# Half of the slices of x on ScalarE's DMA queue

## What was changed

SyncE issues slices 0 and 2 of x, and ScalarE, at the head of its program, slices 1 and 3 on its own queue. Semaphores, addresses and sizes stay as they were.

```diff
@@ SyncE @@
-            for k in range(KD):
+            for k in range(0, KD, 2):
                 sp.dma_start(x_raw[:, k, :], x_cols[k, :, :]).then_inc(x_loaded[k], 16)
             load_w(0)
             sp.dma_start(cos_sin[:, :, :], rope).then_inc(rope_loaded, 16)
@@ ScalarE @@
+            for k in range(1, KD, 2):
+                act.dma_start(x_raw[:, k, :], x_cols[k, :, :]).then_inc(x_loaded[k], 16)
             for k in range(KD):
                 split_x(k)
             split_w(SPLITS[-1][0])
```

## The program it belongs to

```python
q = _rope((x @ wq).reshape(B, S, 32, 128), pos)
k = _rope((x @ wk).reshape(B, S, 8, 128), pos)
v = (x @ wv).reshape(B, S, 8, 128)
allowed = (j <= i) & (j > i - 128)
attn = softmax(where(allowed, q·k * sm_scale, min))
x = _layernorm(x + (attn·v) @ wo)
g = silu(lora(x, w1, a1, b1)) * lora(x, w3, a3, b3)
x = _layernorm(x + lora(g, w2, a2, b2))
```

## Where the time went without the edit

| what | value |
|---|---|
| median of 3 runs | 241.89 us (241.18 to 242.06) |
| the profiled execution's own time | 241.73 us |
| its span on the slowest core (5) | 240.0 us (all cores: 238.9 to 240.0) |
| busy share of TensorE, VectorE, ScalarE, GpSimd | 97%, 77%, 63%, 51% |
| DMA, mean over the span | 147 GB/s |
| slices of x: issue to landing, shortest, median, longest | 3.9, 6.6, 8.2 us |
| mean granted TensorE clock, core 5 | 0.996 |

### One profiled run, no edit

How to read it: one execution, slowest core, us unless ns; L and a number is a source line. 1 busy time by engine, 2 the same in 40 slices (tenths; PEclk the granted TensorE clock), 3 DMA queues, 4 the chain that set the end, 5 groups by cost and what they waited for, 6 DMA issues and landing times.

```text
span 240.0 us, 4285 instructions; the slowest of 8 cores (238.9 to 240.0 us)
## 1 busy us (share of the span) xinstructions
PE 231.9 (97%) x1529; PEld 210.4 (88%) x1529; DVE 185.0 (77%) x282; ACT 151.3 (63%) x328; POOL 123.2 (51%) x126
## 2 busy tenths in 40 slices
PE   6999999999999999999999999999999999999990
PEld 2899899998998989999989999988779989999980
DVE  1568798889989989978989887858586568588664
ACT  3466877786597496595875857647624446666442
POOL 0037988899589859965987749533300000000003
PEclk9999999999999999999999999999999999999998
DMA  6999257153454825526345400199941237860002
GB/s 152 287 274 277 99 189 210 42 179 87 132 171 135 211 54 179 175 95 204 115 159 167 156 28 4 42 310 279 301 153 28 83 92 259 212 250 4 1 0 87
DMA packets 12117, 35.30 MB, mean 147 GB/s; under 512 B 1472, under 2 KB 1856, under 8 KB 12096
## 3 DMA queue, kind: packets, MB, share of 16 engines
q1 hardware_dynamic: 11952, 34.90, 47.9%
q10 hardware_dynamic: 144, 0.13, 0.2%
HBM read 34.50 MB, written 0.52 MB: 146 GB/s over the span
## 4 chain that ended last, share of the span: by engine, by line
PE 89%; DVE 4%; ACT 3%; DMA 2%; issue 0%; ACTq 0%
PE ps_proj L433 11%; PE ps_proj L434 11%; PE ps_proj L435 11%; PE ps_outs L433 7%; PE ps_scores L543 7%; PE ps_outs L434 7%; PE ps_outs L435 7%; PE ps_pt L553 3%; PE ps_proj L519 3%; PE ps_o L435 3%; PE ps_o L434 3%; PE ps_o L433 3%; PE ps_scores L433 2%; PE ps_scores L434 2%; PE ps_scores L435 2%; DMA x_raw<-x_cols 2%
## 5 line engine op out<-in xcount | busy, mean ns | idle before, releaser
L1027 DVE TENSOR_TENSOR w_lo<-w_raw,w_hi 128x1024 fp32r<-128x1024 f32 (+1 forms) x51 | 72.5, 1432 | 6.9 <-ACT w_hi L789 6.7
L789 ACT ACTIVATE w_hi<-w_raw 128x1024 fp32r<-128x1024 f32 (+2 forms) x56 | 51.4, 942 | 4.7 <-DMA w_raw<-weights 4.4
L954 POOL TENSOR_TENSOR swapped<-swapped,cos_sin 128x512 f32<-128x512 f32 (+1 forms) x24 | 29.9, 1248 | 36.2 <-ACT swapped L810 36.2
L824 ACT ACTIVATE probs<-ps_scores,neg_max 128x128 f32<-128x128 f32 x64 | 22.7, 367 | 24.4 <-DVE neg_max L1096 24.3
L433 PE MATMUL ps_proj<-x_hi,w_hi 128*128 128x256 f32 (+1 forms) x120 | 36.2, 301 | 0.0
L434 PE MATMUL ps_proj<-x_lo,w_hi 128*128 128x256 f32 (+1 forms) x120 | 34.8, 290 | 0.0
L435 PE MATMUL ps_proj<-x_hi,w_lo 128*128 128x256 f32 (+1 forms) x120 | 34.7, 289 | 0.0
L980 POOL TENSOR_SCALAR_AFFINE_SELECT masked<-pt_hi 128x512 fp32r<-128x512 f32 x32 | 26.4, 847 | 12.5 <-ACT pt_hi L831 12.5
L988 POOL TENSOR_TENSOR rstd<-var_eps,minus_half 128x1 f32<-128x1 f32 x3 | 1.7, 556 | 60.2 <-DVE var_eps L1134 60.2
L970 POOL TENSOR_TENSOR q_rot<-by_cos,swapped 128x512 f32<-128x512 f32 x16 | 30.7, 1920 | 2.4 <-DVE by_cos L1073 0.3
L433 PE MATMUL ps_outs<-w_hi,o_hi 128*128 128x512 f32 x62 | 24.7, 398 | 0.3 <-DVE o_lo L1027 0.3
(11 more groups left out here) (205 smaller groups left out, 620.1 us busy)
## 6 DMA issues: line engine op xcount, KB each, us to landing
w_raw<-weights SPq DMA_DIRECT2D x41, 512.0 KB, 4.4
w_raw<-weights SPq DMA_DIRECT2D x12, 256.0 KB, 4.0
w_raw_more<-weights SPq DMA_DIRECT2D x5, 512.0 KB, 8.2
w_raw_more<-weights SPq DMA_DIRECT2D x7, 320.0 KB, 4.5
x_raw<-x_cols SPq DMA_DIRECT2D x4, 384.0 KB, 6.6
w_raw<-weights SPq DMA_DIRECT2D x4, 320.0 KB, 8.3
w_raw_more<-weights SPq DMA_DIRECT2D x3, 256.0 KB, 5.8
rows<-x_rows SPq DMA_DIRECT2D x1, 512.0 KB, 4.5
```

Source lines behind the costliest of these rows:

```text
L789: act.activation(w_hi[:, split_slot(chunk), 0:wide], raw_of(chunk, slice(0, wide)), ACT.Copy).then_inc(w_hi_done, 1)
L824: e = act.activation(place, merged_row, ACT.Exp, bias=neg_max[:, s:s + 1], accum_out=sums[:, s:s + 1])
L954: pool.tensor_tensor(part, part, table, ALU.mult).then_inc(by_sin_done, 1)
L1027: dve.tensor_tensor(out_, full, hi, ALU.subtract).then_inc(done, 1)
```

## Forecast, written ahead of the run

The prediction took the start of TensorE's work in the opening, waiting on slice 0, to bound the kernel. Slice 0's 0.5 us delay gave 241.9 + 0.5 = 242.4 us, range 241.2 to 244.2 us.

## On the chip

The edit cost 1.6% of the run time.

| what | before | after |
|---|---|---|
| median of 4 runs each | 241.64 us (241.18 to 242.06) | 245.63 us (244.92 to 246.18) |
| ratio after to before, 95% interval | | 1.0159 (1.0136 to 1.0181) |
| span of the slowest core in the profile | 240.0 us (core 5) | 243.5 us (core 6) |
| spans of all cores | 238.9 to 240.0 us | 238.6 to 243.5 us |
| busy TensorE on the slowest core | 231.9 us | 232.8 us |

A forecast was written before the change was run, and what follows sets the result against it.

The forecast's parts named there:

- TensorE waits for slice 0 and has 2.1 us to spare for slice 1: Opening: slice 1's high part is ready at 8.04 us, 2.1 us before TensorE wants it; only slice 0's landing matters.
- the second queue shares the engines' rate and doesn't add to it: Opening transfers: engines already fully busy at 387 GB/s between 3 and 4 us, so two queues split that rate.
- slice 0 loses 0.5 us, at most 1.0 us: Slice 0's landing: 0.5 us later if half of slice 1's 393 KB goes ahead of its end, 1.0 us if all.
- a table load first would keep ScalarE's transfers back by a microsecond: ScalarE's start: if its 1.28 us table load came first, its transfers start over a microsecond late and slice 0 loses little.
- a later start gives a part back: TensorE's opening: if its rate still doubles near 9.5 us, fewer matmuls run at the slow rate; no size given.
- worst case: Opening: doubling put off by 2 to 3 us loses another 1 to 1.5 us; with the full microsecond, 244.2 us.
- the loss is one number for the kernel: Whole kernel: one loss of 0.5 us added to 241.9 us, with no separate figures for the cores.

## Review

### Why the prediction was wrong

The main cause of the slowdown is that the first slice of x lands late: in the profiles on the slowest core 6.55 us after its issue instead of 3.92 us. Where only slice 0 was put behind slice 1, on one queue and with no second one, the ratio was 1.014 (1.0075 to 1.0204) against the change's 1.0159. The direction and the mechanism of the late landing were seen; the price was put at 0.5 us and was 4.0 us by the medians (241.64 to 245.63 us).

- **That TensorE waits for slice 0 and has 2.1 us to spare for slice 1: held.** The landing of the others bought nothing. When only the last slice, the least urgent, was put at the head of the second queue, the kernel still took 244.79 us against 241.05 us.
- **That the second queue shares the engines' rate and doesn't add to it: held.** Both queues' first slices landed 6.6 and 6.7 us after their issue. Over all eight cores the stretch from 2.0 to 7.4 us had 1.24 MB a core with one queue and 1.25 MB with two.
- **That slice 0 loses 0.5 us, at most 1.0 us, the bytes ahead of it divided by 387 GB/s: this is the step that failed.** The rate was that of the best microsecond of the opening. Until slice 0 had landed, the slowest core moved 0.67 MB at a mean of 247 GB/s before and 1.06 MB at 196 GB/s after. The further 0.39 MB at 247 GB/s are 1.6 us, and 1.06 MB at 196 instead of 247 GB/s another 1.1 us, together 2.7 us, where slice 0 came 2.6 us later. The low 196 GB/s is that core's own: cores 1, 3, 4 and 7 had 253 to 269 GB/s in the same stretch. The share was wrong too: not half of a slice went with slice 0, but all of slice 1, and parts of slices 2 and 3; on the average of the cores 0.60 MB had passed by its landing before, and 1.09 MB after. A better number stood in the trace before, in the rows that tell when ScalarE started on each slice: 4.73 us for slice 0 and 7.20 us for slice 1 on the slowest core, 4.28 and 6.61 us on the average. Slice 0 sharing with slice 1 lands about when slice 1 did, 2.3 to 2.5 us later, and after the change it started at 6.72 us on the average.
- **That a table load first would keep ScalarE's transfers back by a microsecond: didn't happen.** ScalarE issued both at 0.79 us and loaded its table behind them, 1.28 us from 1.71 us on.
- **That a later start gives a part back, since TensorE's rate doubles at its own time: true on some cores, and the contrary on the slowest.** Before, the slowest core (5) doubled its rate at 9.5 us, 3.9 us after its first matmul on slice 0; after, the slowest (6) did so near 14.3 us, 6 us after it. This cost 0.9 us more: 3.53 us later at the projections, of which 2.63 us at the first matmul. On cores 3, 4 and 7 the matmuls were quick from the first on slice 0, and the stretch to the projections took 0.5 to 1.7 us less than before. On the average of the cores that stretch was 8.6 us in both kernels. The prediction had the slow rate as its worst case, with 1 to 1.5 us, and reached only 244.2 us with it because the late landing stood there with 1.0 us. With 16 fillers instead of 8 ahead of slice 0 and both queues as changed the kernel took 242.75 us, ratio 1.007. That win back of more than half of the loss is in part what the kernel before itself lost to the slow rate: on its slowest core 1.8 of the 2.7 us that the slow rate cost after the change.
- **That the loss is one number for the kernel: it isn't.** The time is that of the slowest of 8 cores. On the average of the cores the span rose by 2.0 us, from 239.3 to 241.3 us; three cores stayed where they had been (238.6 to 239.6 us) and the slowest rose by 3.5 us. What delays the cores unequally is paid for at its worst: in each pair of neighbouring cores one started slice 0 1.1 to 2.0 us after the other, where it had been 0.6 to 1.0 us.

Three things stay open. The 64 KB identity matrix sent at the head of the second queue made the kernel 0.9% slower (ratio 1.0087) and slice 0 start 0.56 us later on the average; but on the slowest core of its profile the time went to a late transfer of weights, with a wait of 1.63 us, so what the small transfer does was not isolated. The same transfer sent behind slice 0 showed no cost (ratio 1.0004, 0.9956 to 1.0052). Why one core of each pair moved about a fifth fewer bytes than the other in the same stretch is not known; on the average two queues moved as much as one. And how much 16 fillers would bring the kernel before was not run.

### What to carry to other kernels

Where the first transfer is what the kernel waits for, nothing else of size should be in flight with it: here one further transfer of 393 KB beside or ahead of it cost 1.4 to 1.6%. A second queue doesn't add bandwidth to full engines, it takes away the order in which the transfers finish. The price of two transfers side by side is better taken from the landing time of the second one in the trace (here 2.3 to 2.5 us, measured 2.4 us on the average) than from its bytes over the best rate in a window. And where a compute engine has a slow rate ahead of a quick one, look at how long the slow one lasts on every core: here it lasted no longer on the average, and longer on the core that set the time.

### What the runs showed of the hardware

- TensorE's rate doubled at times that differed by core and weren't tied to the program: the first quick matmul stands at 5.3 to 9.5 us before, and at 6.2 to 14.3 us after. The same matmul of 384 columns takes 0.32 us below it, which is 1.2 GHz for a column a cycle, and 0.17 to 0.18 us above it, near 2.4 GHz. The profile's granted clock reads 1.00 in these stretches at both rates, so in an opening the durations must be read. The Trainium skill, page "TensorE: Matmul & The Clock Gate", section "What's actually happening", tells of these two levels and that recent activity decides between them; the run with 16 fillers agrees, with the quick rate on all 8 cores from their first matmul on slice 0.
- The length of the wait ahead of slice 0 doesn't tell the rate behind it by itself. After the change, the first matmuls were quick behind an idle time of 1.1 to 2.1 us (cores 3, 4 and 7) and slow, for 3.1 to 6.0 us, behind 2.4 to 3.4 us. But with slice 0 second on one queue they were slow behind 1.5 us (core 2) and quick behind 2.3 us (core 0), and before the change core 5 was slow for 3.9 us behind 0.5 us.
- Two neighbouring cores didn't load at the same speed in the opening. After the change, from 2.0 to 7.4 us, one core of each pair (0 and 1, 2 and 3, 4 and 5, 6 and 7) moved 1.06 to 1.15 MB and the other 1.37 to 1.45 MB; with 16 fillers it was 1.18 to 1.24 against 1.40 to 1.48 MB (with core 1 now the slower of its pair), and with slice 3 alone on the second queue 1.20 to 1.22 against 1.45 to 1.47 MB.
- A transfer issued late on a quiet queue didn't overtake a busy one: the slice issued by ScalarE at 4.47 us, beside a backlog of weights on SyncE's queue, took 9.5 us and had 0.39 of the 2.61 MB that moved meanwhile, where the same size had taken 3.9 to 8.2 us in the kernel before. The Trainium skill, page "DMA: Bandwidth & Descriptors", section "Queues, rings and completion order", says that each DMA engine takes turns between the queues that have work, packet by packet; that fits slices 0 and 1 landing together. By it alone the late slice would have had half of the turns, an estimate of 0.39 MB at half of the 274 GB/s moved meanwhile, or about 2.9 us; the measured 9.5 us decide, and why they differ is open.
